# Nine block products a head in a long convolution, a joined pair of blocks, and a new order of work in the second group

## The edit

From head 12 on (`PLAIN = 12`), a fifth block is kept beside the four of `kv`: the sum of blocks 0 and 1. Its product with tap block 2 is made first, in the bank of output block 3, copied by ScalarE to `zs`, and added by VectorE to output blocks 2 and 3 before the queries are multiplied in. Blocks 2 and 3 then need one product each with a difference of tap blocks (`tstep`, block 1 minus block 2 for block 2 of the output, block 3 minus block 2 for block 3). That makes nine block products, 27 matmuls. The differences are made once, by VectorE ahead of the first head, and go through `step_dram`; the taps of a head are then loaded in two DMAs. `kvh`, `kvl` and the rounding work on five blocks. `prod` becomes one buffer. For the second group (`first_steps`) the order on all engines is written out anew: the taps of heads 4 to 7 are loaded ahead of pieces of the shared weights, one such piece goes from VectorE to GpSimd, and the transposes of the next queries move behind `gate_up(0, 4)`.

```diff
+    KB = LB + 1
+    PLAIN = 3 * GH
...
-        prod = place("prod", [P, 2, LB, HD * B // 2, HD, 2], fp32)
+        prod = place("prod", [P, LB, HD * B // 2, HD, 2], fp32)
...
             def load_toep(n, k):
 
                 h = toep_dram[n]
-                src = bass.AP(h.tensor, h.offset, [[1, P], [TW, 2], [1, L]])
-                sp.dma_start(toep[k][:].bitcast(fp32), src).then_inc(toep_in[k], 16)
+                if plain(n):
+                    src = bass.AP(h.tensor, h.offset, [[1, P], [TW, 2], [1, L]])
+                    sp.dma_start(toep[k][:].bitcast(fp32), src).then_inc(toep_in[k], 16)
+                else:
+                    src = bass.AP(h.tensor, h.offset + P, [[1, P], [TW, 2], [1, L - P]])
+                    sp.dma_start(tlast[k][:].bitcast(fp32), src).then_inc(toep_in[k], 16)
+                    h = step_dram[n]
+                    src = bass.AP(h.tensor, h.offset, [[1, P], [2 * P, 4], [1, P]])
+                    sp.dma_start(tstep[k][:].rearrange("p h d c -> p (h d) c").bitcast(fp32), src)\
+                        .then_inc(toep_in[k], 16)
...
-            def load_split_slot(piece):
-                sp.wait_ge(sw_h, piece - 1)
-                low_done(sp, piece - 2)
-                load_shared(piece)
-
-
+            sp.wait_ge(steps_hl, 1)
+            sp.dma_start(step_dram, stephl[:].rearrange("n h d c -> n (h d) c").bitcast(fp32)).then_inc(steps_out, 16)
+
+            sp.wait_ge(conv, 3)
+            sp.wait_ge(taps_out, 16)
+            load_toep(4, 0)
             sp.wait_ge(sw_h, 1)
             low_done(sp, 0)
             load_shared(3)
-            sp.wait_ge(conv, 3)
-            sp.wait_ge(taps_out, 16)
-            load_toep(4, 0)
             sp.wait_ge(c_tr, TT * 2)
             load_group(2)
             sp.wait_ge(conv, 4)
             load_toep(5, 1)
             load_shared(LB)
-
-            sp.wait_ge(conv, 5)
-            load_toep(6, 0)
             sp.wait_ge(sw_h, 3)
             low_done(sp, 2)
             load_shared(LB + 1)
-            load_split_slot(LB + 2)
+            sp.wait_ge(conv, 5)
+            load_toep(6, 0)
+            store(xn_g, xn, 0, t_nrm, xn_out, 0)
             sp.wait_ge(conv, 6)
             load_toep(7, 1)
-            store(xn_g, xn, 0, t_nrm, xn_out, 0)
             sp.wait_ge(x1_ok, TT)
             sp.wait_ge(c_tr, TT * 3)
             load_group(3)
             sp.wait_ge(conv, 7)
             load_toep(8, 0)
+            low_done(sp, LB)
+            load_shared(LB + 2)
             sp.wait_ge(conv, 8)
             load_toep(9, 1)
+            sp.wait_ge(steps_out, 16)
...
+            def joined(n, s):
+                def block(k):
+                    return lambda a: tlast[s][:, a, (LB - 2 - k) * P:(LB - 1 - k) * P]
+
+                def step(k):
+                    return lambda a: tstep[s][:, a, k, :]
+
+                def terms(lb, parts):
+                    for i, (m, taps_of) in enumerate(parts):
+                        for a, b in PASSES:
+                            last = pe.matmul(yb[:, lb, 0:PW], taps_of(a), (kvh, kvl)[b][:, s, m, :],
+                                             start=(i == 0 and (a, b) == PASSES[0]),
+                                             stop=(i == len(parts) - 1 and (a, b) == PASSES[-1]))
+                    return last
+
+                terms(3, ((LB, block(2)),)).then_inc(z_mm, 1)
+                terms(0, ((0, block(0)),))
+                terms(1, ((0, block(1)), (1, block(0))))
+                terms(2, ((1, step(1)), (2, block(0))))
+                pe.wait_ge(z_cp, n - (PLAIN - 1))
+                terms(3, ((0, step(0)), (2, block(1)), (3, block(0)))).then_inc(conv, 1)
...
+                if prep and chunk:
                     prep_q(g + 1)
                 convolve(GH * g + 3, 3)
                 if post:
                     gate_up(g - 1, 4)
+                if prep and not chunk:
+                    prep_q(g + 1)
...
-                act.activation(kvh[:, s, :, :], kv[:, s, :, :], ACT.Copy).then_inc(kv_h, 1)
+                nb = LB if plain(n) else KB
+                act.activation(kvh[:, s, 0:nb, :], kv[:, s, 0:nb, :], ACT.Copy).then_inc(kv_h, 1)
+
+            def copy_z(n):
+                if not plain(n):
+                    act.wait_ge(z_mm, n - (PLAIN - 1))
+                    act.activation(zs[:], yb[:, 3, 0:PW], ACT.Copy).then_inc(z_cp, 1)
...
+            def gated(g, i):
+                silu(g, i)
+                round_mid(g, i)
+
+            def first_steps():
+                split_shared(LB)
+                norm_tokens(0)
+                act.wait_ge(taps_out, 16)
+                act.wait_ge(steps_out, 16)
+                round_tokens(0)
+                round_kv(GH + 2, 0)
+                split_shared(LB + 1)
+                evacuate(kT, 2, c_tr, k_ev, kv_m, GH - 1)
+                gated(0, 0)
+                silu(0, 1)
+                round_kv(GH + 3, 1)
+                round_mid(0, 1)
+                keep_scores(0)
+                gated(0, 2)
+                gated(0, 3)
+                norm_q(2)
+                round_kv(GH + 4, 0)
+                gated(0, 4)
+                evacuate(qT, 2, q_tr, q_ev, d_mul, GH)
+                split_shared(LB + 2)
+                gated(0, 5)
+                round_kv(GH + 5, 1)
...
-                last.then_inc(kv_m, 1)
+                if plain(n):
+                    last.then_inc(kv_m, 1)
+                else:
+                    last.then_inc(kv_p, 1)
+                    pool.wait_ge(kv_p, n - (PLAIN - 1))
+                    pool.tensor_tensor(kv[:, s, LB, :], kv[:, s, 0, :], kv[:, s, 1, :], ALU.add).then_inc(kv_m, 1)
...
-                pool.tensor_tensor(kvl[:, s, :, :], kv[:, s, :, :], kvh[:, s, :, :].bitcast(fp32), ALU.subtract)\
+                nb = LB if plain(n) else KB
+                pool.tensor_tensor(kvl[:, s, 0:nb, :], kv[:, s, 0:nb, :], kvh[:, s, 0:nb, :].bitcast(fp32), ALU.subtract)\
...
+            def first_steps():
+                inverse_t(0)
+                split_shared(3)
+                pairs(GH + 2, 1, 2)
+                low_kv(GH + 2, 0)
+                pairs(GH + 3, 1, 3)
+                split_shared(LB)
+                low_kv(GH + 3, 1)
+                pool.wait_ge(kv_l, GH)
+                low_rest(0)
+                pool.wait_ge(rest_l, 1)
+                low_mid(0, 1)
+                pairs(GH + 4, 2, 0)
+                low_mid(0, 2)
+                inverse_x(2)
+                low_mid(0, 3)
+                low_kv(GH + 4, 0)
+                low_mid(0, 4)
+                pairs(GH + 5, 2, 1)
+                low_mid(0, 5)
+                low_kv(GH + 5, 1)
...
+            def join(n):
+                if not plain(n):
+                    dve.wait_ge(conv, n + 1)
+                    dve.wait_ge(z_cp, n - (PLAIN - 1))
+                    both = yb[:, 2:LB, 0:PW]
+                    dve.tensor_tensor(both, both, zs[:].unsqueeze(1).broadcast_to([P, 2, PW]), ALU.add).then_inc(z_ok, 1)
...
-                wait(dve, d_sum, n - 1)
+                wait(dve, d_sum, n)
...
+            def first_steps():
+                add_x(0)
+                multiply(GH, 1, 0)
+                low_tokens(0)
+                add_up(GH, 1, 0)
+                multiply(GH + 1, 1, 1)
+                middle(0, 0)
+                add_up(GH + 1, 1, 1)
+                middle(0, 1)
+                multiply(GH + 2, 1, 2)
+                middle(0, 2)
+                add_up(GH + 2, 1, 2)
+                prep_stats(2)
+                middle(0, 3)
+                multiply(GH + 3, 1, 3)
+                middle(0, 4)
+                add_up(GH + 3, 1, 3)
+                middle(0, 5)
+                split_shared(LB + 1)
+                split_shared(LB + 2)
...
+            dve.tensor_tensor(steps_of[:, 0, :], pad[:, 0:2 * P], pad[:, P:3 * P], ALU.subtract)
+            link(dve.tensor_tensor(steps_of[:, 1, :], pad[:, 2 * P:4 * P], pad[:, P:3 * P], ALU.subtract))
+            link(dve.tensor_copy(stephl[:, 0, :, :], steps_of[:]))
+            dve.tensor_tensor(stephl[:, 1, :, :], steps_of[:], stephl[:, 0, :, :].bitcast(fp32), ALU.subtract)\
+                .then_inc(steps_hl, 1)
+            dve.wait_ge(steps_hl, 1)
             dve.wait_ge(first_out, 16)
-            dve.wait_ge(taps_out, 16)
...
-            steps(0, True, False, False)
-            steps(1, True, True, False, (None, 4, 5, 6))
-            steps(2, True, True, True)
+            head(0, 0, 0)
+            head(1, 0, 1)
+            gate_low()
+            head(2, 0, 2)
+            head(3, 0, 3)
+            first_steps()
+            steps(2, True)
...
```

More of the change, by code:

```diff
@@ L158, in xattn_moe_kernel @@
         qT = place("qT", [P, 2, LB, GR * B], fp32)
-        kv = place("kv", [P, 2, LB, PW], fp32)
+        kv = place("kv", [P, 2, KB, PW], fp32)
         kv_more = []
         kvh_at = cursor[0]
-        kvh = place("kvh", [P, 2, LB, PW], fp32r)
-        kvl = place("kvl", [P, 2, LB, PW], fp32r)
```

(125 more changed lines are left out.)

88 lines of the change are left out of this document (32 added, 56 removed).

## The program it belongs to

```python
kv = jnp.einsum('bhil,bhjl->bijhl', k_, v_)          # k_ and v_ are both ctx: symmetric in i, j
y = jnp.fft.irfft(jnp.fft.rfft(kv, n=fft_size) * kernel_f, n=fft_size)[..., :L]   # L = 512
out = y + kv * D[None, None, None, :, None]
out = jnp.einsum('bijhl,bhil->bjhl', out, q_)        # q_ = layernorm(x)
...
x = x + out                                          # first half of the layer
shared = jax.nn.silu(x @ sw_gate) * (x @ sw_up) @ sw_down      # on layernorm(x)
x = x + experts(layernorm(x)) + shared
```

## The kernel as it stood

| what | value |
|---|---|
| time, median of 3 runs | 631.21 us (630.94 to 631.49) |
| the profiled execution | 631.33 us, span in the trace 629.4 us |
| TensorE busy | 595.8 us (95%) |
| VectorE busy | 474.6 us (75%) |
| GpSimd busy | 357.4 us (57%) |
| ScalarE busy | 279.2 us (44%) |
| mean granted clock of TensorE | 0.983 |
| TensorE's share of the chain of waits | 81% |
| VectorE busy from 30 to 40 us | 9.93 us of 10 |
| TensorE busy from 90 to 340 us | 250 us of 250 |
| sixth group: VectorE ends the tokens' low part (`low_tokens`) | at 194.65 us |
| sixth group: TensorE starts the transposes that wait for it | at 195.71 us |

### Profiler output for the unedited kernel

How to read it: one execution, slowest core, us unless ns; L and a number is a source line. 1 busy time by engine, 2 the same in 40 slices (tenths; PEclk the granted TensorE clock), 3 DMA queues, 4 the chain that set the end, 5 groups by cost and what they waited for, 6 DMA issues and landing times.

```text
span 629.4 us, 13570 instructions
## 1 busy us (share of the span) xinstructions
PE 595.8 (95%) x4447; PEld 559.8 (89%) x4447; DVE 474.6 (75%) x1256; ACT 279.2 (44%) x501; POOL 357.4 (57%) x480
## 2 busy tenths in 40 slices
PE   4979699999999999999999999999999999999993
PEld 3769599999999999999999987999999999999992
DVE  5989958758678677777589768899888878887640
ACT  2515423423423423424343243565566556655741
POOL 6988866857767666676662174148443443333342
PEclk9989889999999999999999999999999999999997
DMA  7472524325125215222131063779887778888543
GB/s 185 172 212 68 153 82 140 95 68 156 47 68 167 66 51 149 67 83 83 33 102 34 1 205 117 250 230 261 227 244 223 218 211 241 234 231 240 154 54 48
DMA packets 49882, 89.27 MB, mean 142 GB/s; under 512 B 3924, under 2 KB 20308, under 8 KB 49832
## 3 DMA queue, kind: packets, MB, share of 16 engines
q1 hardware_dynamic: 42560, 71.77, 36.3%
q0 software_dynamic: 7168, 16.78, 12.8%
q10 hardware_dynamic: 104, 0.08, 0.0%
HBM read 71.66 MB, written 16.95 MB: 141 GB/s over the span
## 4 chain that ended last, share of the span: by engine, by line
PE 81%; DVE 6%; issue 4%; POOL 3%; DMA 2%; ACT 1%; SPq 1%; DVEq 0%; POOLq 0%; ACTq 0%
PE gu L623 17%; PE yb L553 16%; PE gu L769 15%; PE mb L786 10%; PE gu L661 8%; PE yb L769 6%; PE mb L502 4%; PE yb L502 2%; DMA x_t<-in_x_dram 1%; DVE prod L1377 1%; DMA toep<-toeplitz_taps 1%; DVE prod L1379 1%; PE yb L740 1%; PE mb L661 1%; POOL kv L1156 1%
## 5 line engine op out<-in xcount | busy, mean ns | idle before, releaser
L623 PE MATMUL gu<-xT,sw 128*128 128x256 f32 (+2 forms) x1104 | 136.2, 281 | 0.3 <-issue 0.3
L623 PEld LDWEIGHTS gu<-xT,sw 128*128 128x128 f32 (+2 forms) x1104 | 131.9, 180 | 0.9 <-issue 0.7
L553 PE MATMUL yb<-kvh,toep 128*128 128x288 f32 x554 | 118.9, 302 | 4.7 <-POOL kvl L1167 4.7
L1377 DVE TENSOR_TENSOR prod<-yb,qT 128x64 f32<-128x64 f32 (+10 forms) x272 | 73.6, 281 | 43.6 <-PE yb L553 42.4
L1156 POOL TENSOR_TENSOR kv<-kT 128x256 f32 (+3 forms) x232 | 104.5, 487 | 0.0
L1167 POOL TENSOR_TENSOR kvl<-kv,kvh 128x1152 fp32r<-128x1152 f32 x28 | 75.0, 2678 | 51.0 <-ACT kvh L895 50.8
L553 PEld LDWEIGHTS yb<-kvh,toep 128*128 128x128 f32 x554 | 93.2, 193 | 4.9 <-issue 4.9
L553 PE MATMUL yb<-kvl,toep 128*128 128x288 f32 x277 | 83.2, 300 | 0.0
L1396 DVE TENSOR_REDUCE oT<-prod 128x256 f32<-128x2048 f32 x32 | 72.8, 2276 | 0.1
L895 ACT ACTIVATE kvh<-kv 128x1152 fp32r<-128x1152 f32 x28 | 32.5, 1166 | 80.9 <-PE yb L553 50.0
L1379 DVE TENSOR_TENSOR prod<-yb,qT 128x96 f32<-128x96 f32 (+10 forms) x238 | 62.9, 264 | 0.0
(11 more groups left out here) (202 smaller groups left out, 1110.4 us busy)
## 6 DMA issues: line engine op xcount, KB each, us to landing
toep<-toeplitz_taps SPq DMA_DIRECT2D x28, 512.0 KB, 3.6
raw_w<-in_L_ffn_w_gate_dram SPq DMA_DIRECT2D x16, 704.0 KB, 8.0
raw_w<-in_L_ffn_w_up_dram SPq DMA_DIRECT2D x16, 704.0 KB, 9.4
raw_d<-in_L_ffn_w_down_dram SPq DMA_DIRECT2D x16, 512.0 KB, 4.3
c_t<-in_ctx_dram SPq DMA_DIRECT2D x16, 256.0 KB, 4.5
x_t<-in_x_dram SPq DMA_DIRECT2D x16, 256.0 KB, 4.7
normalised_tokens<-xn SPq DMA_DIRECT2D x16, 256.0 KB, 2.9
out_dram<-yo SPq DMA_DIRECT2D x16, 256.0 KB, 2.8
```

The source lines that it names most:

```text
L553: last = pe.matmul(bank[:, at, 0:PW], toep[s][:, a, d:d + P], rhs[:, s, m, :], start=(i == 0), stop=(i == len(steps) - 1))
L623: last = pe.matmul(bank[0:m, u * GT:(u + 1) * GT], sw[:, c, a, col:col + m], xT[:, c, b, :], start=(c == 0 and (a, b) == PASSES[0]), stop= ...
L1377: last = dve.tensor_tensor(prod[:, s, lo:hi, d * B // 2:HD * B // 2, d, :], pair, first, ALU.mult)
```

## Forecast, written ahead of the run

TensorE was taken to set the time from 85 us to the end of the groups. From 631.2 us, less 7.9 (matmuls) and 7.5 (second group), plus 1.5 (differences) and 1.5 (join), came 618.8; predicted 619 us, 614 to 626.

## On the chip

New time over old: 0.9832, so faster.

The changed kernel takes 620.58 us (median of 4 runs, 620.47 to 620.93) against 631.35 us (630.94 to 631.80) in the same comparison: ratio 0.9832, 95% interval 0.9817 to 0.9848, or 10.8 us less. The profiled execution spans 618.4 us, 11.0 us less.

What follows compares the result with a forecast made beforehand.

Steps and rivals of the forecast that it cites:

- 60 matmuls fewer: From 85 us to the groups' end TensorE sets the time; three matmuls fewer for each of 20 heads save 7.9 us.
- The join lies beside TensorE's work in the loop: In the loop, adding 576 PSUM columns takes 0.7 us a head, with about a microsecond to spare.
- in the last group it costs 1.5 us: In the last group, where VectorE also starts the routing, the join was counted as 1.5 us lost.
- Head 7 waited for its taps and not for GpSimd: Group two: 4.74 us idle ahead of head 7 comes from taps queued behind two weight pieces; the new order loads them earlier.
- the half clock afterwards: Group two: TensorE's clock at 0.50 and 0.71 costs half of 3.09 us and 0.29 of 5 us, 3.0 us in all.
- of 9.1 us in the second group 7.5 are counted: Group two: idle of 1.41 and 4.74 us plus 3.0 us of clock make 9.1 us, of which 7.5 counted.
- The tap differences cost 1.5 us at the start: Before the first head VectorE, the limit there, makes the tap differences; estimated to add 1.5 us.
- Orders: Second group: the gain from the new order of work, counted as 7.5 us of a possible 9.1 us.
- products, net of the join: Heads with nine products: 7.9 us saved by fewer matmuls, less 1.5 us lost to the join in the last group.
- base: Whole kernel before the change: the 631.2 us from which the forecast's gains and losses were counted.

## Review

### Why the prediction was right, and which sizes were off

The forecast was 619 us, in the range 614 to 626; the kernel takes 620.6 us. The main cause of the 10.8 us is twofold. With ten products but the new orders (and the one product buffer) and no tap differences, the kernel took 625.1 us against 631.4, so 6.3 us come from the orders; going from ten products to nine, with the differences in both, took it from 625.8 to 620.6 us, so 5.2 us come from the products. Making the differences costs 0.7 us. Of the orders only one was timed alone: head 7's taps loaded ahead of a piece of weights, in the kernel before, are worth 3.5 us. The other orders were not separated.

- *TensorE sets the time in the loop, so 60 matmuls fewer are worth 7.9 us.* Right in mechanism and gross size. TensorE was busy for all of the loop; a head of 27 matmuls takes 3.56 to 3.59 us and one of 30 takes 3.98 us, 0.13 us a matmul. With the shared product made twice (30 matmuls, the rest as changed) the time rose by 6.1 us, to 626.6 us.
- *The join lies beside TensorE's work in the loop and costs nothing; in the last group it costs 1.5 us.* This step was mis-sized. The slack was read rightly, 1.06 us between VectorE's low part of the tokens and the transposes that wait for it. But the join put VectorE off by 0.8 us and not 0.7, and, what the step left out, TensorE itself came sooner by the 0.4 us a head that the three matmuls had taken. That is 1.2 us against 1.06, and VectorE's part came last. Each of the four loop stages lost 0.32 us (43.14 us, and 42.82 us with the join cut to 8 columns), 1.3 us in all. The last stage gave back 1.4 us: three heads should have saved 1.2 us there, and it took 0.2 us more. Of that, 0.33 us is a wait for the copy of the shared product, which ScalarE makes behind a table load, and 0.8 us is a longer wait for VectorE's last sum (1.08 us, 0.30 us before); the rest, 0.3 us, is not placed. So the 1.5 us for the last group were about right, and the loss in the loop was put at nothing. Cutting the join to 8 columns brought the kernel from 620.6 to 618.6 us.
- *Head 7 waited for its taps and not for GpSimd, and the half clock afterwards cost 3 us; of 9.1 us in the second group 7.5 are counted.* The cause was right. Head 7's taps were issued at 70.81 us behind a piece of weights that waited for VectorE, while GpSimd's part had ended at 67.33 us; with only that order changed, the 4.74 us of idle fell to 0.24 us and the kernel took 627.8 us against 631.3. The clock's part was 2.8 us (head 7 took 6.75 us and not 3.97), and 1.6 us of it were still lost in that run. With all new orders both idle times went, the granted clock stayed at 1.00 from 60 to 340 us (the full level, 2.4 GHz) where it had fallen to 0.50 (the lower, 1.2 GHz) after 4.74 us of idle, and the stage became 8.6 us shorter. What the step missed is the next stage, where TensorE came 1.9 us later than before: by the trace it waits there for GpSimd, once for a low part made behind the products of head 9, and once for the tokens' scale, which GpSimd works out behind the products of head 10, 3.4 us after its input was there. No run changed GpSimd's order, so this rests on the trace; moving one split of VectorE, which slowed GpSimd's products, changed the time by less than could be measured (620.5 us). The orders are worth 6.3 us net and not 7.5. The 1.6 us that were taken off the 9.1 had no term of their own, so that 7.5 came near is in part luck.
- *The tap differences cost 1.5 us at the start.* Right in kind: without them the kernel took 625.1 us and not 625.8, 0.7 us, about half. The ranges of the two overlap a little, and that VectorE is the limit there rests on the trace, where TensorE waits 4.3 us for its sum with and without them.

The errors partly cancelled, so 619 us is nearer to the time than its terms. Orders came out 1.2 us short and products, net of the join, 1.2 us short (5.2 for 6.4), while the differences cost 0.8 us less than feared: 1.6 us in the sum, which is the miss (618.8 against 620.6, from a base 0.15 us higher).

### What to carry to other kernels

Work that moves from a saturated engine to one with room costs time where the second hands results to the first. Set it against the slack of the tightest such hand-over and not against the mean busy share: here 0.8 us of join and 0.4 us of faster TensorE met 1.06 us. The speed-up of the saturated engine shortens the slack too. Where an in-order queue of DMAs holds a load that nothing blocks behind one that waits for another engine, the profile may name a third engine for the wait; compare the end of the named work with the issue time of the load. When a stage is sped up, look at the engines that fed it with room to spare: here the second group became 8.6 us shorter, and TensorE then lost 1.9 us in waits for GpSimd.

### What the runs showed of the hardware

- TensorE's clock at gaps in its work. With gaps of 1.41 and 4.74 us, the second up to 76.91 us, the mean granted clock was 0.53 from 72.5 to 75 us, 0.50 (the lower level) from 75 to 82 us and 1.00 from 83 us on. With two gaps of 1.51 and 0.24 us, the second up to 74.23 us, it was 0.85 from 72.5 to 75 us, 0.50 from 75 to 77 us and 1.00 from 78 us on. So it fell to the same level where the long gap was gone, but for a shorter time.
- The start of the kernel varies between traces of kernels that are alike there: group 2's first mark was at 42.02 us before the change and at 43.89 us with only a later load moved, with a granted clock of 0.69 and 0.51 from 40 to 45 us. A difference of a microsecond there in two single traces proves nothing.
- A dependent VectorE instruction behind an addition of 576 columns in PSUM, with a semaphore between them, started 0.30 us after that had ended (0.24 us one head later). Ahead of the same instruction a gap of 0.28 us stood before the change too, so this is not a price of the addition.
- Eight of GpSimd's products of 256 columns took 3.56 us where no VectorE instruction with two SBUF inputs ran, 4.42 us beside one split of VectorE and 5.35 us beside two.
